# A graph layer whose gathers are shared: three of every 64 tiles of node rows are fetched by SyncE, ScalarE and VectorE

**Profile.** One profiled execution on the slowest core, in us unless ns is written; L12 is line 12 of the kernel. 1 busy time (PEld: TensorE's weight loads), 2 busy tenths in 40 slices (PEclk: granted clock), 3 DMA queues, 4 the chain that ended last, 5 costly groups with the idle time before them and its releaser, 6 DMA issues.

```text
span 2081.6 us, 32559 instructions
## 1 busy us (share of the span) xinstructions
PE 1582.6 (76%) x7556; PEld 885.2 (43%) x7556; DVE 1263.8 (61%) x6935; ACT 764.6 (37%) x1453; POOL 1502.1 (72%) x1594
## 2 busy tenths in 40 slices
PE   3678887777777777777787777777777777877788
PEld 2344444444444444344444444443444434434445
DVE  6677765666666555565556556565565555556555
ACT  5535443444443333333333333333333333333333
POOL 7567777777777777777777777777777777777712
PEclk9789989989989988988889889888888898888889
DMA  9322222222222222222222222222222222222101
GB/s 220 91 55 58 57 56 52 51 51 52 56 52 51 51 52 51 53 56 51 52 52 56 52 51 51 52 56 51 52 51 56 52 51 52 52 51 57 43 17 47
DMA packets 168271, 118.15 MB, mean 57 GB/s; under 512 B 30481, under 2 KB 141450, under 8 KB 168234
## 3 DMA queue, kind: packets, MB, share of 16 engines
q0 software_dynamic: 50048, 51.30, 12.5%
q1 hardware_dynamic: 118042, 65.85, 11.2%
q10 hardware_dynamic: 144, 0.63, 0.1%
HBM read 107.84 MB, written 6.40 MB: 55 GB/s over the span
## 4 chain that ended last, share of the span: by engine, by line
POOL 64%; issue 21%; PE 9%; DVE 2%; ACT 2%; DMA 1%; DVEq 0%; POOLq 0%; ACTq 0%
POOL hrow L400 64%; ACT hn L461 1%; PE l L916 1%; PE l L914 1%; PE agg L924 1%; PE l L1022 1%; DVE onehot L722 1%; PE l L936 1%; PE l L1029 1%; PE l L1034 1%; PE l L896 1%; PE ta L1045 1%; DVE hrow L728 1%; PE tb L1045 0%; ACT h L497 0%
## 5 line engine op out<-in xcount | busy, mean ns | idle before, releaser
L400 POOL DMA_INDIRECT hrow<-h_tab,src_tab x1500 | 1419.6, 946 | 463.8 <-issue 455.5
L722 DVE TENSOR_SCALAR onehot<-iota,dst_tab,rstd 128x64 f32<-128x64 f32 x1564 | 381.0, 336 | 0.0
L904 PE MATMUL ta<-ident,hrow 128*128 128x128 f32 x782 | 160.4, 340 | 270.7 <-DMA hrow<-h_tab,src_tab 255.7
L896 PE MATMUL l<-h,w 128*128 128x512 f32 x392 | 221.1, 646 | 151.6 <-ACT h L497 150.1
L480 ACT ACTIVATE h<-l,w 128x512 f32<-128x512 f32 x196 | 134.5, 686 | 475.7 <-PE l L916 475.7
L914 PE MATMUL l<-xT,w 128*128 128x512 f32 x392 | 285.5, 822 | 0.0
L904 PEld LDWEIGHTS ta<-ident,hrow 128*128 128x128 f32 x782 | 104.4, 167 | 424.5 <-DMA hrow<-h_tab,src_tab 394.7
L916 PE MATMUL l<-xT,w 128*128 128x512 f32 x392 | 250.8, 728 | 2.8 <-ACT xT L475 2.8
L676 DVE BATCH_NORM_STATS2 bn<-t2a 128x6 f32<-128x64 f32 x784 | 112.6, 217 | 216.0 <-PE t2a L910 216.0
L676 DVE BATCH_NORM_STATS2 bn<-t2b 128x6 f32<-128x64 f32 x780 | 112.1, 217 | 194.6 <-PE t2b L910 194.0
L924 PE MATMUL agg<-onehot,cen 128*64 128x64 f32 x3128 | 225.3, 226 | 3.6 <-DVE onehot L722 3.6
(11 more groups left out here) (155 smaller groups left out, 1601.7 us busy)
## 6 DMA issues: line engine op xcount, KB each, us to landing
arow<-in_edge_attr_dram SPq DMA_DIRECT2D x195, 256.0 KB
hrow<-h_tab,src_tab POOLq DMA_INDIRECT x1500
node_in<-zeros SPq DMA_DIRECT2D x1, 3328.0 KB, 23.7
xn<-in_x_dram SPq DMA_DIRECT2D x3, 1024.0 KB, 8.8
h_tab<-hn SPq DMA_DIRECT2D x3, 1024.0 KB
out_dram<-res SPq DMA_DIRECT2D x12, 256.0 KB, 2.1
nat<-in_src_dram SPq DMA_DIRECT2D x1, 768.0 KB
nat<-in_dst_dram SPq DMA_DIRECT2D x1, 768.0 KB
```

Of the source, the lines that this page charges most:

```text
L400: pool.indirect_dma_start(out=hrow[0:n, g % SLOTS, j, :], out_offset=None, in_=table, in_offset=bass.IndirectOffsetOnAxis(ap=indices(j)[0: ...
L722: last = nc.vector.tensor_scalar(onehot[:, j, q, :], iota[:, :], dst_tab[:, bass.ds(i * CPG - CPG + q // 2, 1), q % 2:q % 2 + 1], rstd[:, ...
L896: pe.matmul(ps_l2[:, 0:m], wl2[:, :], h1[:, 0:m], start=True, stop=True).then_inc(s_l2, 1)
L904: last = pe.transpose(ps_ta[:, c * P:(c + 1) * P], hrow[:, s, 2 * c:2 * c + 2, :].rearrange("p t d -> p (t d)"), ident[:, :])
```

**Old kernel.**

| | before |
|---|---|
| median of 3 runs | 2085.55 us (2082.65 to 2086.16) |
| the profiled execution's own time | 2083.39 us |
| its span in the trace | 2081.6 us |
| GpSimd busy | 1502.1 us, 72% |
| TensorE busy (matmuls) | 1582.6 us, 76% |
| VectorE busy | 1263.8 us, 61% |
| ScalarE busy | 764.6 us, 37% |
| chain that ended last | GpSimd 64%, issue 21%, TensorE 9% |
| mean granted clock of TensorE | 0.88 of full speed |

**Computes.**

```python
h = relu(layernorm(x))                              # 12500 x 64, no gain, no shift
msg = mlp1(concat([h[src], edge_attr], axis=1))     # three relu layers of 64, layernorm, linear
agg = segment_sum(msg, dst, num_segments=12500)
out = x + h + mlp2(concat([h, agg, u[0]], axis=1))  # the same shape of MLP on every node
```

**Patch.**

- `SLOTS` goes from 4 to 8, and the groups that gather raw rows (`RAWS`) from 8 to 5. All four pieces of the node table are normalized and stored ahead of the first edge iteration, 5/8 of each piece on ScalarE and 3/8 on VectorE; `hs` and its relu are gone.
- The transposed node table, kept in the upper 64 partitions of `node_in`, is filled in 26 iterations from group 4 on, four tiles in each, instead of two in each of 52.
- From group 35 on the loop runs in 19 turns of eight groups. In each turn the last tile of one group is left out of the gathers, and SyncE copies its 128 rows one by one from `h_tab` into `own`, 19 in each iteration, at addresses read into registers.
- In each turn the last two tiles of another group are left out as well. ScalarE and VectorE copy their 128 columns each from the transposed node table into `xO`, 19 in each of seven iterations, also at addresses read into registers; that group's first layer reads `xO` instead of `xT`.

```diff
-    SLOTS = 4
+    SLOTS = 8
-    RAWS = 8
-    I0 = RAWS + 1
-    I1 = I0 + PARTS
+    RAWS = 5
+    I0 = 4
+    I1 = I0 + NBE + 5
+    TURNS = (GROUPS - 3 - I1) // SLOTS
+    I2 = I1 + TURNS * SLOTS
+    OWN = I1 + 3
+    EACH = 19
+    COLG = I1 + SLOTS - 1
+    COLS_EACH = 19
...
+    HANDED = {}
+    for m in range(TURNS):
+        HANDED[OWN + m * SLOTS] = (TILES - 1,)
+    for m in range(TURNS):
+        HANDED[COLG + m * SLOTS] = (TILES - 2, TILES - 1)
+    def taken(g):
+        if g < GROUPS - 1:
+            return [(j, P) for j in range(TILES) if j not in HANDED.get(g, ())]
+        return [(j, TAILROWS[j // 2]) for j in range(2 * TAILC)]
...
 # SyncE
+            with sp.Fori(0, TURNS) as m:
+                for q in range(SLOTS):
+                    load_attr(m * SLOTS + (OWN - 5 + q), (OWN - 5 + q) % 2)
+                    if q == 0:
+                        sp.wait_ge(s_tra, m * SLOTS + (OWN - SLOTS + 1))
+                    p0, p1 = min(P, q * EACH), min(P, (q + 1) * EACH)
+                    if p1 > p0:
+                        sp.reg_load(own_regs[0:p1 - p0], own_src[0:1, bass.ds(m, 1), p0:p1])
+                        own_rows = [sp.snap(r, min_val=0, max_val=N - 1) for r in own_regs[0:p1 - p0]]
+                        for p in range(p0, p1):
+                            sp.dma_start(own[p:p + 1, :], h_tab[bass.ds(own_rows[p - p0], 1), :]).then_inc(s_own, 16)
...
 # GpSimd
-                for j, n in enumerate(rows_of):
+                for j, n in taken(g):
                     pool.indirect_dma_start(
...
 # ScalarE
+                def columns(c0, c1):
+                    if cols is not None:
+                        p0, p1, m = cols
+                        for p in range(min(p0 + c0, p1), min(p0 + c1, p1)):
+                            act.activation(xO[H:P, (CPG - 1) * P + p:(CPG - 1) * P + p + 1],
+                                           node_in[H:P, bass.ds(col_rows[p - p0], 1)], ACT.Copy)
+                if cols is not None:
+                    p0, p1, m = cols
+                    act.reg_load(col_regs[0:p1 - p0], col_src[0:1, 1, bass.ds(m, 1), p0:p1])
+                    col_rows = [act.snap(r, min_val=0, max_val=N - 1) for r in col_regs[0:p1 - p0]]
+                columns(0, 5)
                 if mid:
                     act.wait_ge(s_l2, i)
...
+                columns(5, 10)
                 if opens:
                     act.wait_ge(s_tra, i + 1)
...
+                columns(10, COLS_EACH)
                 if opens:
                     act.wait_ge(s_l0, i + 1)
...
 # VectorE, ahead of the statistics
+                if cols is not None:
+                    p0, p1, m = cols
+                    dve.reg_load(col_regs[0:p1 - p0], col_src[0:1, 0, bass.ds(m, 1), p0:p1])
+                    col_rows = [dve.snap(r, min_val=0, max_val=N - 1) for r in col_regs[0:p1 - p0]]
+                    if p0 == 0:
+                        dve.wait_ge(s_l0, i)
+                    for p in range(p0, p1):
+                        last = nc.vector.tensor_copy(xO[0:H, (CPG - 1) * P + p:(CPG - 1) * P + p + 1],
+                                                     node_in[H:P, bass.ds(col_rows[p - p0], 1)])
+                    if p1 == P:
+                        last.then_inc(s_cold, 1)
...
 # TensorE
+                    if owned is not None:
+                        pe.transpose(ps_ta[0:H, (CPG - 1) * P:CPG * P], hrow[:, s, TILES - 2, :], ident[:, :])
+                        pe.wait_ge(s_own, owned)
+                        last = pe.matmul(ps_ta[H:P, (CPG - 1) * P:CPG * P], own[:, :], ident[:, :], start=True, stop=True)
...
+                    if colled is not None:
+                        pe.wait_ge(s_cold, colled)
+                    x0 = xT if colled is None else xO
+                    pe.matmul(ps_l0[:, 0:n], wl0h[:, :], x0[:, 0:n], start=False, stop=True).then_inc(s_l0, 1)
```

More of the change, by code:

```diff
@@ L79, in gnn_layer, with landed @@
     TAILROWS = [min(P, (E - FULL * GROUP - c * CHUNK) // 2) for c in range(TAILC)]
+    HANDED = {}
[7 more added lines that the diff above has]
+        return [(j, TAILROWS[j // 2]) for j in range(2 * TAILC)]
+    def landed(g):
+        return 16 * sum(len(taken(h)) for h in range(g % SLOTS, g + 1, SLOTS))
     h_tab = nc.dram_tensor("h_tab", [N, H], f32).ap()
@@ L104, in gnn_layer @@
         idx = sb("idx", [P, 2, TILES], i32)
+        own = sb("own", [P, H])
+        own_src = sb("own_src", [1, TURNS, P], i32)
+        xO = sb("xO", [P, NODES])
+        assert 2 * TURNS * P <= NBE * HALF * H
+        col_src = hn[0:1, :, :].rearrange("o a d -> o (a d)")[:, 0:2 * TURNS * P].bitcast(i32).rearrange(
+            "o (t m p) -> o t m p", t=2, p=P)
         xT = sb("xT", [P, GROUP])
@@ L168, in gnn_layer @@
         s_tstat = sem("s_tstat")
-        s_hn = sem("s_hn")
+        s_hn, s_hnv = sem("s_hn"), sem("s_hnv")
+        s_own, s_ownix = sem("s_own"), sem("s_ownix")
+        s_colix, s_cold = sem("s_colix"), sem("s_cold")
         s_tabst = sem("s_tabst")
-        s_hs = sem("s_hs")
         s_var, s_root = sem("s_var"), sem("s_root")
@@ L225, in tiles, with tile_sources @@
         def tiles(p):
-            return XPIECES[p][0] * HALF, XPIECES[p][1] * HALF
+            t0, t1 = XPIECES[p][0] * HALF, XPIECES[p][1] * HALF
+            return t0, t0 + (t1 - t0) * 5 // 8, t1
+        def tile_sources(g, t):
+            e0 = g * GROUP + (CPG - 1) * CHUNK
+            return src[e0:e0 + TURNS * SLOTS * GROUP].rearrange("(o m e) -> o m e", o=1, e=SLOTS * GROUP)[:, :, t:CHUNK:2]
         block = ctx.enter_context(nc.Block())
@@ L300, in store_h @@
                 sp.wait_ge(s_hn, p + 1)
+                sp.wait_ge(s_hnv, p + 1)
                 if p + 1 < len(XPIECES):
@@ L317, in _ @@
                          node_tail(x)).then_inc(s_x[-1], 16)
+            load_nat(1, dst, s_natd)
+            first_attr(0)
+            first_attr(1)
+            store_h(0)
+            store_h(1)
             with nc.allow_non_contiguous_dma("one value of each chunk"):
@@ L320, in _ @@
                              dst.rearrange("(o e) -> o e", o=1)[:, 0:(REALC - 1) * CHUNK + 1:CHUNK]).then_inc(s_base, 16)
-            first_attr(1)
+            store_h(2)
+            store_h(3)
             sp.dma_start(node_in[0:H, 0:NBE * NODES].rearrange("d (b n) -> d b n", n=NODES),
@@ L324, in _ @@
             sp.dma_start(node_in[0:H, NBE * NODES:AGGW], zeros[:, 0:WIN]).then_inc(s_zeroa, 16)
[L325 to L336, removed]
+            for g in range(2, 5):
+                load_attr(g, g % 2)
+            for g in range(5, 9):
+                load_attr(g, g % 2)
+            with sp.Fori(9, 33, 2) as g:
+                load_attr(g, 1)
+                load_attr(g + 1, 0)
+            with nc.allow_non_contiguous_dma("every other value"):
+                sp.dma_start(own_src[0:1, :, :], tile_sources(OWN, 1)).then_inc(s_ownix, 16)
+            sp.wait_ge(s_xs, 2 * NBE)
+            sp.wait_ge(s_hTc, NBE)
+            with nc.allow_non_contiguous_dma("every other value"):
+                for t in range(2):
+                    sp.dma_start(col_src[0:1, t, :, :], tile_sources(COLG, t)).then_inc(s_colix, 16)
+            sp.wait_ge(s_ownix, 16)
+            own_regs = [sp.alloc_register(f"own_row{c}") for c in range(EACH)]
+            with sp.Fori(0, TURNS) as m:
[9 more added lines that the diff above has]
+                            sp.dma_start(own[p:p + 1, :], h_tab[bass.ds(own_rows[p - p0], 1), :]).then_inc(s_own, 16)
+            for g in range(OWN - 5 + TURNS * SLOTS, GROUPS - 1):
+                load_attr(g, g % 2)
             g = GROUPS - 1
@@ L395, in _, with gather @@
             pool.tensor_tensor(lnw[:, 2, :], lnw[:, 2, :], ident[0:H, 0:H], ALU.add).then_inc(s_const, 1)
-            def gather(g, table, rows_of, indices):
-                for j, n in enumerate(rows_of):
+            def gather(g, table, indices):
+                for j, n in taken(g):
                     pool.indirect_dma_start(
@@ L404, in _ @@
             for g in range(GROUPS):
-                rows_of = [P] * TILES if g < GROUPS - 1 else [n for n in TAILROWS for t in range(2)]
                 if g < 2:
                     pool.wait_ge(s_ix[g], 16)
-                    gather(g, x, rows_of, lambda j: idx[:, g, j:j + 1])
+                    gather(g, x, lambda j: idx[:, g, j:j + 1])
                     continue
@@ L415, in _ @@
                     pool.wait_ge(s_tra, g - SLOTS + 1)
-                gather(g, x if g < RAWS else h_tab, rows_of, lambda j: src_tab[:, g * CPG + j // 2, j % 2:j % 2 + 1])
+                gather(g, x if g < RAWS else h_tab, lambda j: src_tab[:, g * CPG + j // 2, j % 2:j % 2 + 1])
             pool.wait_ge(s_flag, 1)
@@ L452, in node_root, with node_piece, edge_iter @@
             def node_root(p):
-                t0, t1 = tiles(p)
+                t0, _, t1 = tiles(p)
                 act.wait_ge(s_tvar, p + 1)
```

(117 more changed lines are left out.)

52 lines of the change are left out of this document (16 added, 36 removed).

**Forecast.** GpSimd's gathers were taken to set the pace: 2085.5 - 72 (57 gathers) - 6 (start) + 5 (columns showing) = 2012 us, between 1990 and 2065; faster 0.78, within 0.2% 0.04, slower 0.18.

**After the run.** The kernel now needs 14.7% more time.

The changed kernel took 2390.65 us (median of 4 runs, 2389.2 to 2393.41) against 2085.24 us (median of 4 runs beside it): a ratio of 1.1468, 95% interval 1.1449 to 1.1488. The forecast was 2012 us.

The account below looks back on a forecast made before the run.

Parts of the forecast that it names:

- GpSimd sets the pace before, and 57 gathers are worth 72 us: GpSimd's gathers: 1.256 us for each tile of 128 rows; 3 of 64 dropped, 19 times, takes 72 us off the chain.
- Eight slots and the early table win 6 us: Kernel start: eight slots and a table made first win back about half of nine gathers, 6 us; a new table wait remains.
- nine missing gathers: Second 60 us: GpSimd issued 39 gathers where the steady rate gives 48, as four slots made it wait.
- 19 copies on VectorE and 19 on ScalarE cost perhaps half of 2.9 and 5.5 us: Column copies per group: at most 2.9 us on VectorE and 5.5 us on ScalarE, perhaps half when pipelined.
- I put 5 us down for groups where the columns show: Whole kernel: 5 us added for groups where column copies show, TensorE having little room left at 9.5 us a group.
- the way to the other side: Register loads and addresses make 19 copies cost over 4 us a group; 10.7 us loop, near 2150 us; slower 0.18.
- have no price in these rows: SyncE's 128 row copies: the prediction said the profile rows it cited gave no price for them.

**Why the prediction was wrong.**

**The main cause.** The change lost 305 us because the row and column numbers are read into registers in the instruction streams of VectorE, ScalarE and SyncE, and those loads are long: 19 registers took 4.28 us on VectorE, 4.06 us on ScalarE and 4.03 us on SyncE when the load began off a multiple of 16 bytes, as five of the seven loads of a turn do (one of them, of 14 registers, at 3.17 us). For 4.1 us of the 4.28 nothing else runs on VectorE, and an iteration with such a load of 19 grew to 12.9 to 13.3 us, where GpSimd needs 10 us for a group; a turn of eight took 95.6 us instead of 79.7. Dealing rows and columns out 20 at a time instead of 19, so that every load began at a multiple of 16 bytes, brought the kernel from 2390.65 to 2115.28 us with the same transfers and copies and as many loads. With SyncE's rows given back to GpSimd the kernel took 2378.46 us, and when the columns were then copied from fixed addresses, without their loads and register work, 2024.57 us.

**GpSimd sets the pace before, and 57 gathers are worth 72 us.** Right as far as it goes. Where GpSimd still led, with no rows and with the columns copied from fixed addresses, 38 gathers fewer than in the kernel with neither rows nor columns gave 50 us (2074.38 to 2024.57), 1.31 us each against 1.256 us in the sum. In the changed kernel GpSimd no longer led and the gathers saved were worth nothing; it sat 388 us (304.5 + 83.5) waiting for a slot that TensorE had not yet freed.

**Eight slots and the early table win 6 us.** Right in mechanism, a little small: with rows and columns both given back to GpSimd the kernel took 2074.38 us, 9.9 us less than before, and GpSimd's waits for a slot fell from 17.4 us to 0.3 us. All nine missing gathers of the second 60 us came back, not half; a new wait of GpSimd for the table did not appear.

**19 copies on VectorE and 19 on ScalarE cost perhaps half of 2.9 and 5.5 us.** Right about the copies: 19 stood 2.42 us on VectorE with addresses in registers and 1.29 us with fixed ones, and with fixed addresses the whole of them hid in waits. The step that failed is "I put 5 us down for groups where the columns show": the sum priced the copies alone, from rows of copies, and gave the loads ahead of them nothing. They were named only as the way to the other side, at "over 4 us a group" with the copies; the load alone was 4.28 us, with 0.45 us of register work after it, and the loop needed 13.2 us and not 10.7. So that way was right in kind, at a chance of 0.18, and its 2150 us were 241 us short. Its 10.7 us in seven of eight groups is what the loop came to once rows and columns were dealt out by 20 and every load began at a multiple of 16 bytes (10.1 to 10.7 us, 2115.28 us); so even with the short loads the kernel stayed 30 us over the one before.

The prediction left out a row of the trace before that would have priced half of it: there VectorE reads four numbers into registers in each iteration, 0.343 us, while its one-hot matrices still run and ahead of a wait for TensorE, so that it delayed nothing there (at 1005.0 us, with matrices until 1005.6 and the statistics at 1008.2). Scaled to 19 it gives 1.6 us, close to the 1.80 us of a load that begins at a multiple of 16 bytes, but not the 4.28 us of the others.

The Trainium skill has a figure: "Runtime: NRT & Kernel Launch", section "Instruction fetch mechanics", gives about 200 ns for each register, even in bulk; the page's loads come from HBM. By that 19 registers would be an estimated 3.8 us; these loads are from SBUF, and those that begin off a multiple of 16 bytes come near it, at 4.28 / 19 = 0.225 us a register, while the others do not, at 1.35 / 20 = 0.068 us.

**SyncE's 128 row copies "have no price in these rows".** A term left out of the sum counts as zero, and it was not zero: this is the second step that failed. With the columns given back to GpSimd the rows alone took the kernel to 2317.15 us, 243 us over the kernel with neither. A transfer took SyncE 0.42 us (8.05 us for 19), 54 us a turn, and its loads 22.7 us more (4 x 4.04 + 3.03 + 1.78 + 1.77); with the register work, the attribute loads and a wait for TensorE a turn took 92.0 us. In the changed kernel this second limit is hidden behind VectorE's: giving back the rows alone won 12 us. SyncE looked free because it spends its time waiting, but what counts is the time that it needs from one use of the single row buffer to the next.

**What stays open.** Whether ScalarE's loads alone would hold the loop was not run; in the changed kernel they also came right ahead of the second layer's activation, and the run with fixed addresses took out both engines' loads at once. Nor were SyncE's transfers tried from fixed addresses: the trace splits their 0.42 us into 0.228 us of DMA instruction, 0.066 us of register work and gaps, but what the address alone costs was not measured. That a load is shorter by where it begins is shown; why the chip does it is not.

**What to carry to other kernels.**

Work at addresses that come from data has two prices: the operations, and the loads of the addresses into registers, which in these traces stand in the engine's own instruction stream, are not counted as busy and appear as "issue" in front of the operation. Look for such a load in the trace before, and price it on every engine that gets one, the queue engine too. When work is taken off the leading engine, write down for each other engine its whole time for one turn, queue included; if two new limits stand side by side, undoing one alone shows only how far the other lies below it (here 12 us for the rows and 74 for the columns, of 316 for both).

**What the runs showed of the hardware.**

The time of a register load from SBUF depends on where it begins. Those of the kernel before are of 4 registers at multiples of 16 bytes; those of the kernel with rows and columns by 20 are of 20, and the shortest of 8:

```profile
L651 DVEq TENSOR_LOAD <-base_row x196: 339/343/1167, 74.6 to 1994.5; - x196
```

```profile
L725 DVEq TENSOR_LOAD <-hn x133: 593/1349/1365, 402.7 to 1938.3; - x133
```

Off such a multiple 14 registers took 3.17 us and 19 took 4.28 us, 0.23 us each. On it 4, 8 and 20 took 0.34, 0.59 and 1.35 us, that is 0.25 us for every four; 19 took 1.80 us, which is what 16 in fours and three single ones would make by these numbers, 0.34 + 3 x 0.25 + 3 x 0.225 = 1.77 us. Twenty registers at a multiple are thus cheaper than 19. Of the offsets of the changed kernel 152 and 456, multiples of 8, are among the slow ones, and 304, no multiple of 32, is fast. ScalarE (4.06, 1.68 and 1.26 us) and SyncE (4.03, 1.77 and 1.36 us) show the same for 19 off a multiple, 19 on it and 20 on it. The Trainium skill, "Advanced Engine Details and Errata", section "Memory Cachelines", speaks of 16-byte cachelines in SBUF; no run here shows that they are the reason.

A one-column copy on VectorE follows the one before it after 0.127 us with its address in a register (19 in 2.42 us) and after 0.068 us with a fixed one (19 in 1.29 us). The difference is the register operation of each copy, 57 ns in VectorE's queue.
